# Gated attention and feed-forward block: the last round and the drain laid out anew

**Profile.** One profiled execution on the slowest core, in us unless ns is written; L12 is line 12 of the kernel. 1 busy time (PEld: TensorE's weight loads), 2 busy tenths in 40 slices (PEclk: granted clock), 3 DMA queues, 4 the chain that ended last, 5 costly groups with the idle time before them and its releaser, 6 DMA issues. The chain is left out here.

```text
span 400.4 us, 8099 instructions
## 1 busy us (share of the span) xinstructions
PE 292.5 (73%) x2228; PEld 247.6 (62%) x2228; DVE 356.6 (89%) x1838; ACT 272.3 (68%) x630; POOL 227.7 (57%) x376
## 2 busy tenths in 40 slices
PE   1664563596969697887969697878788787968694
PEld 0343351485848586775858485767677575858583
DVE  6997786899999999999999999999999999955673
ACT  4898755787777766857687767768585868473244
POOL 7535566756657564766767565748567676425000
PEclk9997565599999989898999989999989999976999
DMA  7583200202020200203020201102030300000001
GB/s 214 107 255 101 64 1 1 63 2 64 2 64 2 69 12 5 74 0 79 2 76 2 77 3 40 38 7 72 1 79 1 86 7 2 15 0 1 15 15 39
DMA packets 26760, 17.56 MB, mean 44 GB/s; under 512 B 3621, under 2 KB 26713, under 8 KB 26716
## 3 DMA queue, kind: packets, MB, share of 16 engines
q1 hardware_dynamic: 26716, 17.05, 15.9%
HBM read 14.95 MB, written 2.10 MB: 43 GB/s over the span
## 5 line engine op out<-in xcount | busy, mean ns | idle before, releaser
L1219 DVE MATCH_REPLACE8 wk<-top,wk 128x154 f32<-128x154 f32 x384 | 112.7, 305 | 0.0
L1213 DVE MAX8 top<-wk 128x8 f32<-128x154 f32 x384 | 94.5, 303 | 0.0
L682 PE MATMUL ps_a<-hid,diag 128*128 128x128 f32 x648 | 87.2, 283 | 0.0
L682 PEld LDWEIGHTS ps_a<-hid,diag 128*128 128x128 f32 x648 | 81.0, 192 | 1.2 <-issue 0.2
L618 PE MATMUL ps_s<-kbd,qT 128*128 128x308 f32 x124 | 48.9, 527 | 18.9 <-ACT ex L932 14.2
L932 ACT ACTIVATE ex<-ps_s,negmax 128x154 f32<-128x154 f32 x124 | 46.5, 400 | 0.4 <-DVE negmax L1203 0.3
L467 POOL TENSOR_TENSOR z<-th,yrow 128x1024 f32<-128x1024 f32 x13 | 30.7, 2359 | 23.6 <-ACT th L1013 23.6
L618 PEld LDWEIGHTS ps_s<-kbd,qT 128*128 128x128 f32 x124 | 25.2, 226 | 29.8 <-ACT ex L932 17.8
L1219 DVE MATCH_REPLACE8 wk<-top,wt 128x154 f32<-128x154 f32 x128 | 37.1, 304 | 0.0
L637 PE MATMUL ps_b<-ident,ex 128*128 128x128 f32 x124 | 23.4, 322 | 17.4 <-POOL ex L443 17.3
L451 POOL TENSOR_TENSOR hid<-hraw,dqrow 128x1024 f32<-128x1024 f32 x15 | 35.5, 2364 | 0.7 <-ACT dqrow L1054 0.7
(11 more groups left out here) (168 smaller groups left out, 697.1 us busy)
## 6 DMA issues: line engine op xcount, KB each, us to landing
wt<-in_fside_Bx8xSxS_dram SPq DMA_DIRECT2D x15, 616.0 KB, 4.6
out_dram<-res SPq DMA_DIRECT2D x16, 128.0 KB, 4.4
xs<-in_x_dram SPq DMA_DIRECT2D x1, 1536.0 KB, 8.6
hid<-in_L_ffn_w_dram SPq DMA_DIRECT2D x1, 1024.0 KB, 8.3
hid<-in_L_ffn_w_dram SPq DMA_DIRECT2D x2, 512.0 KB, 4.7
wt<-in_fside_Bx8xSxS_dram SPq DMA_DIRECT2D x2, 308.0 KB, 3.6
xs<-in_x_dram SPq DMA_DIRECT2D x2, 128.0 KB, 3.5
ctx_main<-in_ctx_dram SPq DMA_DIRECT2D x2, 128.0 KB
```

What stands on the lines that cost most here:

```text
L682: mm = pe.matmul(y_ps(s)[:, c], diag[:, c, k], hid[:, c, ds(col + k, P)], start=False, stop=(k == 2))
L1213: found[h] = step(dve.max(top8[:, h], src[:, u, h]))
L1219: ins = dve.match_replace(wk[:, u, h], top8[:, h], src[:, u, h], KNOCKED)
```

**Starting point.**

- median of 3 runs: 406.12 us (404.32 to 408.07)
- profiled execution: 402.21 us, span 400.4 us
- mean granted TensorE clock: 0.915
- VectorE busy: 356.6 us (89%)
- TensorE matmul busy: 292.5 us (73%)
- ScalarE busy: 272.3 us (68%)
- GpSimd busy: 227.7 us (57%)

**Computes.**

```python
# x (2, 1024, 256), ctx (2, 154, 256), fside (2, 8, 1024, 154)
x = x + tanh(g_xattn) * xattn(layernorm(x), ctx, ctx, fside, gamma, beta)
x = x + tanh(g_ffn)   * ffn(layernorm(x), w1, conv_w, conv_b, w2)

def xattn(q, k, v, attention_weight, gamma, beta):      # 8 heads of 32
    probs = softmax(einsum('bhqd,bhkd->bhqk', qh, kh))
    rank = argsort(argsort(-attention_weight))
    probs = probs * (rank < 32)                          # top 32 of 154 keys
    probs = probs / (sum(probs) + 1e-5)
    out = einsum('bhqk,bhkd->bhqd', probs, vh)           # heads joined again
    return (out - mu) * rsqrt(var + 1e-5) * gamma + beta

def ffn(x, w1, conv_w, conv_b, w2):                      # 256 -> 1024 -> 256
    h = bit_linear(x, w1)                    # rows quantised to int8, weights ternary
    h = depthwise_conv1d(h, conv_w, conv_b)  # 3 taps along the sequence
    return bit_linear(silu(h), w2)
```

**Change tried.**

- Tile 13's convolution has `ps_s` as its home, tile 14's `ps_a`, tile 15's `ps_b` (before: `ps_a`, `ps_s`, `ps_b`). The attention transposes of tile 15 go to `ps_a`, their remainders to `ps_m`, and are copied by two instructions each.
- Chunks 0 to 2 of tile 13's convolution are made by TensorE in the last round, before tile 14's hidden rows exist: the last column goes without its right-hand tap, which `edge_column` adds on VectorE later. Chunks 3 to 7 follow in the drain. Tile 14's chunks 4 to 7 are made in the same way.
- The first four chunks of tiles 14 and 15 are made in SBUF (`yrow`): the centre tap by ScalarE (`centre_taps`), the side taps by VectorE (`side_taps`). Tile 13 has no more taps on VectorE.
- VectorE makes tile 12's silu and rescales tile 14's hidden rows from PSUM; before, ScalarE copied or added one and GpSimd multiplied. The outputs of tiles 12 and 13 are scaled by ScalarE and added by GpSimd, tile 15's values are quantised by VectorE.
- tanh and silu of tiles 14 and 15 go in halves; tile 15's hidden rows are rescaled in halves; the order of the last round and of the drain changes on TensorE, ScalarE and VectorE.

```diff
         def pair_of(s):
-            if isinstance(s, int) and s >= NT - 2:
-                return [ps_s, ps_b][s - (NT - 2)]
+            if isinstance(s, int) and s >= NT - 3:
+                return [ps_s, ps_a, ps_b][s - (NT - 3)]
             return ps_a
...
+        def zi_ps(s):
+            if s == NT - 4:
+                return ps_o[:, :].bitcast(F16)
+            if s == NT - 1:
+                return ps_s[:, 0].bitcast(F16)
+            return m16
...
 # GpSimd
             def drain():
-                twice_silu(NT - 4)
+                add_output(NT - 5, (NT - 5) % 2)
                 make_rstd(NT - 1, 1)
-                rescale_hid(NT - 2)
                 make_rstd(NT - 1, 2)
-                add_output(NT - LAG_OUT - 1, (NT - LAG_OUT - 1) % 2)
                 scale_diagonal(NT - 1)
+                add_output(NT - 4, 0)
+                add_output(NT - 3, 1)
...
 # TensorE
+            def last_exT_turn(v, g):
+                t = NT - 1
+                pe.wait_ge(keep_done, 2 * t + g + 1)
+                if g == 0:
+                    pe.wait_ge(yrow_done, NT - 3)
+                for j in range(HG):
+                    pe.transpose(ps_a[:, g, j * P:j * P + P], ex[:, v, HG * g + j, 0:P], ident[:])
+                pe.wait_ge(rem_done, 2 * t + g + 1)
+                if g == 0:
+                    pe.wait_ge(dqr_copied, t)
+                else:
+                    pe.wait_ge(exT_copied, 2 * t + 2)
+                pe.transpose(last_rem_ps(g), ex_rem[:, v, HG * g:HG * g + HG].rearrange("p h k -> p (h k)"),
+                             ident[:]).then_inc(exT_done, 1)
...
                     for k in range(3):
-                        mm = pe.matmul(y_ps(s)[:, c], diag[:, c, k], hid[:, c, ds(col + k, P)],
+                        wide = P if k < 2 or edge else P - 1
+                        mm = pe.matmul(y_ps(s)[:, c, 0:wide], diag[:, c, k], hid[:, c, ds(col + k, wide)],
                                        start=False, stop=(k == 2))
...
                 if live(y):
                     convolve(y, range(HALF, HC))
+                last = i == NT - 1
+                if last:
+                    convolve(NT - 3, range(1), False)
                 if live(s):
                     turn_zi(s)
+                    if last:
+                        convolve(NT - 3, range(1, 3), False)
                     second_product(s, t + 1)
...
             def drain():
                 t = NT - 1
                 v = t % 2
-                attention(t, v)
-                first_product(NT - 2)
                 scale_row(NT - 2)
+                last_exT_turn(v, 0)
+                first_product(NT - 2, range(HALF))
+                last_exT_turn(v, 1)
+                first_product(NT - 2, range(HALF, HC))
+                pe.wait_ge(o_used, t)
+                pe.wait_ge(h2_scaled, t - LAG_OUT + 1)
+                attend(t, 0)
+                attend(t, 1)
                 turn_z(NT - 4)
-                convolve(NT - 3, range(HALF, HC - 2))
+                convolve(NT - 3, range(3, HC))
+                convolve(NT - 2, range(HALF, HC - 2), False)
                 turn_zi(NT - 4)
-                convolve(NT - 3, range(HC - 2, HC))
+                scale_row(t)
                 turn_xi(t, NT - 4, 0)
-                scale_row(t)
+                convolve(NT - 2, range(HC - 2, HC - 1), False)
                 first_product(t)
+                convolve(NT - 2, range(HC - 1, HC), False)
                 second_product(NT - 4, NT)
-                convolve(NT - 2, range(HALF, HC - 2))
+                convolve(NT - 1, range(HALF, HC))
                 turn_z(NT - 3)
-                convolve(NT - 2, range(HC - 2, HC))
-                convolve(NT - 1, range(HALF))
+                turn_z(NT - 2)
                 turn_zi(NT - 3)
-                convolve(NT - 1, range(HALF, HC - 2))
-                turn_z(NT - 2)
-                convolve(NT - 1, range(HC - 2, HC))
                 second_product(NT - 3, NT)
-                last_turn_z()
-                for s in (NT - 2, NT - 1):
-                    turn_zi(s)
-                    second_product(s, NT)
+                turn_z(NT - 1)
+                turn_zi(NT - 2)
+                turn_zi(NT - 1)
+                second_product(NT - 2, NT)
+                second_product(NT - 1, NT)
...
 # ScalarE
+            def centre_taps(s):
+                act.wait_ge(hid_done, s + 1)
+                act.wait_ge(z_done, NT - 3)
+                col = s * P + 2 * batch(s) + 1
+                for c in range(HALF):
+                    act.activation(yrow[:, HALF * (s - NT + 2) + c], hid[:, c, col:col + P], ACT.Identity,
+                                   scale=cw[:, c, 1:2], bias=cbcol[:, c:c + 1]).then_inc(centre_tap, 1)
...
+                if i == NT - 1:
+                    quantise_z(s, u)
+                    half_tanh(y)
+                    normalise(t)
+                    copy_ziT(s)
+                    quantise_x(t)
+                    copy_y(y)
+                    copy_xiT(t)
+                    scale_output(s, u)
+                    return
...
             def drain():
                 t = NT - 1
-                copy_exT(t, 0)
-                copy_exT(t, 1)
-                tanh_and_one(NT - 4)
-                copy_h(NT - 2)
                 copy_scales(NT - 2)
+                last_copy_exT(0)
+                last_copy_exT(1)
+                centre_taps(NT - 2)
                 quantise_z(NT - 4, 0)
+                quantise_x(t)
+                copy_scales(t)
+                copy_xiT(t)
                 copy_ziT(NT - 4)
-                quantise_x(t)
-                copy_xiT(t)
                 half_tanh(NT - 3)
-                copy_scales(t)
+                centre_taps(t)
+                scale_output(NT - 4, 0)
+                half_tanhs(NT - 2)
+                half_tanhs(t)
                 quantise_z(NT - 3, 1)
-                half_tanh(NT - 2)
                 copy_ziT(NT - 3)
-                last_half_tanh(0)
-                last_half_tanh(1)
                 quantise_z(NT - 2, 0)
+                scale_output(NT - 3, 1)
                 copy_ziT(NT - 2)
-                quantise_z(NT - 1, 1)
-                copy_ziT(NT - 1)
+                copy_ziT(t)
...
 # VectorE
                 row = xs[:, ds(t, 1)].rearrange("p a d -> p (a d)")
-                dve.tensor_scalar(xn[:], row, mv[:, 2, 0:1], rstd[:, 2:3], ALU.subtract, ALU.mult).then_inc(xn_done, 1)
+                dve.scalar_tensor_tensor(out=xn[:], in0=row, scalar=mv[:, 2, 0:1], in1=rstd[:, 2:3].to_broadcast([P, D]),
+                                         op0=ALU.subtract, op1=ALU.mult).then_inc(xn_done, 1)
...
+            def side_taps(s, k):
+                wide = P if k == 0 or s == NT - 1 else P - 1
...
+                for c in range(HALF):
...
+                    row = yrow[:, HALF * n + c, 0:wide]
+                    ins = dve.scalar_tensor_tensor(out=row, in0=hid[:, c, col:col + wide], scalar=cw[:, c, k:k + 1],
+                                                   in1=row, op0=ALU.mult, op1=ALU.add)
...
+            def edge_column(s, chunks):
+                dve.wait_ge(hid_done, s + 2)
+                dve.wait_ge(y_done, s + 1)
+                col = (s + 1) * P + 2 * batch(s) + 1
+                a = step(dve.tensor_tensor(edge[:, chunks], hid[:, chunks, col], cw[:, chunks, 2], ALU.mult))
+                dve.wait_ge(dve_step, a)
...
+                own = y_ps(s)[:, chunks, P - 1]
+                dve.tensor_tensor(own, own, edge[:, chunks], ALU.add).then_inc(edge_done, 1)
...
             def drain():
                 t = NT - 1
                 v = t % 2
-                keep_top(t, v, 0)
-                keep_top(t, v, 1)
+                silu(NT - 4)
+                rescale_hid(NT - 2)
                 attention_out(t, v)
-                dq = quantise_mid(NT - 4, 0)
                 attention_add(t)
                 a = result_stats(t)
                 spread(2, a)
+                quantise_mid(NT - 4)
                 quantise_in(t)
-                taps(NT - 3)
-                rescale_hid(t)
+                edge_column(NT - 3, slice(0, 3))
+                side_taps(NT - 2, 0)
+                side_taps(NT - 2, 2)
+                rescale_hid(t, slice(HALF, HC))
+                rescale_hid(t, slice(0, HALF))
+                edge_column(NT - 2, slice(0, HC))
                 silu(NT - 3)
-                dq3 = quantise_mid(NT - 3, 1)
-                taps(NT - 2)
-                output(NT - 4, 0, dq)
-                silu(NT - 2)
-                last_silu(0)
-                dq = quantise_mid(NT - 2, 0)
-                last_silu(1)
-                output(NT - 3, 1, dq3)
+                side_taps(t, 0)
+                side_taps(t, 2)
+                silu_halves(NT - 2)
+                dq = quantise_mid(NT - 3)
+                silu_halves(t)
                 dve.wait_ge(dve_step, dq)
```

(158 more changed lines are left out.)

99 lines of the change are left out of this document (41 added, 58 removed).

**Outcome.** Faster: a run takes 1.2% less time than it did.

The changed kernel takes 400.06 us (median of 4 runs, 398.4 to 401.75) against 405.22 us for the kernel before on the same chip (median of 4 runs). The ratio is 0.9884 with a 95% interval of 0.9834 to 0.9933: about 5 us faster. The ratios leave out executions that took over 1.5% longer than the fastest one of the same kernel; the medians count all. The profiled execution took 398.4 us with a span of 396.6 us.

What follows compares the result with a forecast made beforehand. The prediction took one chain from tile 15's selection, ending at 356 us, to the last store as the bound. Rescale 2.8 us earlier, output near 394 against 397.69: 4 us in all, so 402.0 us (399.5 to 405.0, 8 in 10).

Steps and rivals of the forecast that it cites:

- the same transposes and products, so the attention stays at 362 us: Tile 15's attention: VectorE's 5.98 us wait for the product, until 361.95 us, was left at 362 us.
- the first half gains 2.8 us until tile 15's hidden rows are rescaled: Selection to tile 15's rescale: named savings together about 2 us; rescale ends near 374.3 us, not 377.1, 2.8 us earlier.
- The hand-overs that the forecast counted on: VectorE: tile 12's silu (2.34 us) and quantising moved into waits, tile 14's hidden rows some 6 us earlier, tile 13's taps gone.
- some is given back, as tile 15's transposes stand behind tile 13's second product, until about 386.5 us: Second half, TensorE: tile 15's transposes wait for tile 13's second product until about 386.5 us; output near 394 us.
- The strongest way to the other side, a low clock over the attention and the convolutions: TensorE's clock stays at 0.7 through both products and convolutions; with waiting transposes and edge operations, 407.5 us; no separate chance.
- normalised rows cost 0.3 us less: First half, after tile 15's attention: the normalised rows were to cost about 0.3 us less.

**Why the prediction was right, and where its steps were wrong.**

The forecast was 402.0 us, 4 us less than the 406.12 us known then; measured were 400.06 us, 5.2 us less than the 405.22 us of before in the same set. The time lay in the range, but the largest cause was not in the sum, and that the total came out near is in part luck. Counted from the end of tile 15's selection (at 356 us in the forecast):

| us after the end of the selection | forecast | chunks in the drain | after |
|---|---|---|---|
| tile 15's hidden rows rescaled | 18.3 | 17.68 | 14.50 |
| tile 15's silu done | 26.8 | 26.13 | 22.95 |
| maximum of tile 15 begins | 30.5 | 31.98 | 28.60 |
| last output begins | 38 | 40.19 | 35.34 |

"Chunks in the drain" is the changed kernel with three chunks of tile 13's convolution put back from the last round into the drain. Up to the silu the forecast describes that kernel, and that kernel is no faster than before.

- **Main cause: three chunks of tile 13's convolution, made by TensorE in the last round and not in the drain.** With everything else of the change in place and only these three chunks in the drain, the kernel took 406.02 us, as long as before (405.67 us). The forecast had no term for them. By the traces they bring tile 15's silu 3.2 us nearer to the selection: 2.2 us is their own work, gone from TensorE's chain, and 1.0 us is the attention, whose transposes ran at half clock when the chunks were missing. With the chunks made in both places the kernel took 403.39 us. What else the 6.0 us between 406.02 and 400.06 us are made of is not shown: with the chunks in the drain 1.7 us more lie behind the silu, and tile 15's selection took 27.7 us and not 22.8, both beside half-clock stretches that may fall elsewhere in other executions.
- **The step "the same transposes and products, so the attention stays at 362 us" failed.** The work was the same but not its speed. Before, TensorE was busy for 4.00 of the last 8.5 us of the selection, and then had a granted clock of 0.50 from 358 to 366 us, which is 1.2 GHz; after, it was busy for 6.53 of the same 8.5 us, and the clock stayed at 1.00, 2.4 GHz. The attention product came 3.52 us after the selection's end and not 5.97; with the three chunks in the drain it came after 4.54 us. The Trainium skill's page "TensorE: Matmul & The Clock Gate", section "What's actually happening", says that the lower clock is the default and that activity lifts it; the trace of the kernel before agrees, as the clock fell behind the idle times and was back behind a stretch of 8 us in which TensorE was busy for 7.86. The kernel before with spare matmuls in the last round took 402.8 us and not 405.67: of two profiled executions, one had a clock of 1.00 at the attention and its product after 3.90 us, the other 0.54 and 5.97 us. Of the six profiled executions with more work in the last round one had the fall there, of the two without it both had.
- **The step "the first half gains 2.8 us until tile 15's hidden rows are rescaled" was too small by the chunks.** That point moved from 21.17 to 14.50 us behind the selection, 6.7 us. With the chunks in the drain it moved by 3.5 us, and as the selection itself takes 0.8 us longer, 2.7 us are left, near the forecast's 2.8 us (the terms that it named made about 2). The 3.2 us more are the chunks' work and the clock at the attention.
- **The hand-overs that the forecast counted on were made, and were given back.** Tile 12's silu was on VectorE by 359.67 us, in the wait for attention; tile 14's hidden rows were ready 8.8 us earlier behind the selection (forecast: 6); tile 12's quantising stood behind tile 15's statistics; tile 13's taps were gone from VectorE. In the kernel that has them all without the three early chunks, tile 15's silu was done 26.13 us after the selection and not 35.26, but VectorE then waited 4.33 us for tile 15's transposes, the last output began at 40.19 us and not 41.71, and the kernel is no faster than before (ratio 1.0004, 0.9958 to 1.005). How the layout's parts share this was not taken apart.
- **The step "some is given back, as tile 15's transposes stand behind tile 13's second product, until about 386.5 us" was right in kind.** That is 30.5 us after the selection; measured were 28.60 us. VectorE waited 4.13 us there. With the two exchanged the wait was 0.31 us and the kernel took 396.5 us, 3.6 us less than the changed one (2.7 us by the traces).
- **The strongest way to the other side, a low clock over the attention and the convolutions, did not happen there.** It came later: TensorE was busy for 0.48 of the 2.5 us from 379 to 381.5 us, and the clock was 0.52 from 381.5 to 388 us. Tile 13's second product then took 1.89 us where the same eight matmuls take 1.04 at full clock. This was part of what was given back.
- **The step "normalised rows cost 0.3 us less" had the right size, but its cause is open.** The row took 0.48 us in place of 0.81. In the kernel before, GpSimd was adding an output at the same time:

```profile
369.56 0.81 DVE L1298 TENSOR_SCALAR xn<-xs,mv,rstd 128x256 f32<-128x256 f32 x1 [0.94 <-POOL rstd L417]
```

```profile
369.49 0.72 POOL L481 TENSOR_TENSOR res<-res,xs 128x256 f32<-128x256 f32 x1
```

The change replaced the instruction and also moved that addition, and no run separates the two.

**What to carry to other kernels.**

Idle time on an engine off the critical path is not free when its clock depends on it: read the granted clock of the stretch behind the idle time (0.50 here behind 8.5 us in which TensorE was busy for 4.00), and look for work that can be done early, even incomplete (here a convolution without its last column's right tap), to fill it. Where a filler with no use makes a kernel faster, real work in that place is worth more, since it also leaves the drain: with the three chunks made in both places the kernel took 403.39 us, with them only in the last round 400.06. After such a change look at the in-order queue of the same engine: one short group behind the wrong wait gave back 3.6 us here. And read one profiled execution with care: half-clock stretches fell in other places from one execution to the next, so compare distances within the part that was changed, and not only totals.

**What was not expected of the hardware.**

- Matmuls that nobody reads made the kernel before faster: 402.8 and 403.44 us against 405.67 and 405.05 us. The clock varies between executions of one program: with four spare chunks one execution of 407.31 us had 0.54 over the attention, another of 402.11 us had 1.00 until the attention was done. That is 2.1 us in the drain; the other 3 us between the two lie ahead of it.
- A row of masking on VectorE, 128x104 from two SBUF tensors, took 0.26 us for tile 15's first heads and 0.78 us for the others, when GpSimd was adding an output of tile 11 from 357.09 to 357.82 us. The two rows of VectorE and the one of GpSimd, after the change:

```profile
355.40 0.26 DVE L1534 SCALAR_TENSOR_TENSOR ex_rem<-wk,ex 128x104 f32<-128x104 f32 x1
...
357.16 0.78 DVE L1534 SCALAR_TENSOR_TENSOR ex_rem<-wk,ex 128x104 f32<-128x104 f32 x1
```

```profile
357.09 0.73 POOL L496 TENSOR_TENSOR res<-res,xs 128x256 f32<-128x256 f32 x1 [2.04 <-ACT res L1104]
```

The row ends at 357.94 us, 0.1 us behind the addition. The Trainium skill's page "SBUF — State Buffer", section "SBUF: two separate sides", says that a VectorE operation with two SBUF inputs and a GpSimd operation that reads SBUF exclude each other for the whole instruction; the trace agrees with that. The row took 0.78 us in all four profiled executions of the new layout, where the addition stands beside it, and 0.26 or 0.27 us in all four of the old one, where none does. So the change added 0.5 us on the way to the attention by moving GpSimd's addition there.
